# The factors of a gathered-row multiply: written to PSUM and read from there

**Profile.** The page is one execution under the profiler, slowest core; times in us unless marked ns, Lnnn a source line. Parts: engine busy times, 40 slices in busy tenths (PEclk is TensorE's granted clock), DMA queues, the critical chain, the costliest instruction groups (busy, mean ns, idle before and its releaser), DMA issues. The chain is left out here.

```text
span 3747.9 us, 77017 instructions
## 1 busy us (share of the span) xinstructions
PE 3250.7 (87%) x21109; PEld 2311.9 (62%) x21110; DVE 2582.1 (69%) x7162; ACT 1599.0 (43%) x2907; POOL 2241.6 (60%) x2109
## 2 busy tenths in 40 slices
PE   8937888889888888888898888884999999499998
PEld 4415666666666666666666666662444444288887
DVE  7936877787878788888788788775777777222222
ACT  1114444444444444444444444442666666222222
POOL 4527777777777777777777777760222222244443
PEclk9969999999999999999999999997999999799999
DMA  9965555555655555555555555563555554356664
GB/s 284 337 197 167 175 164 172 165 173 165 174 164 172 165 172 168 173 165 169 169 175 167 175 162 176 166 130 104 176 193 172 190 181 169 112 168 179 180 179 138
DMA packets 409424, 654.12 MB, mean 175 GB/s; under 512 B 110282, under 2 KB 295539, under 8 KB 409181
## 3 DMA queue, kind: packets, MB, share of 16 engines
q1 hardware_dynamic: 307965, 357.22, 30.4%
q0 software_dynamic: 101376, 296.04, 27.9%
HBM read 499.17 MB, written 156.73 MB: 175 GB/s over the span
## 5 line engine op out<-in xcount | busy, mean ns | idle before, releaser
L383 POOL DMA_INDIRECT xl<-xl_d,idx x1584 | 1765.1, 1114 | 491.7 <-issue 482.3
L552 ACT ACTIVATE s<-psz 128x512 f32<-128x512 f32 x792 | 474.7, 599 | 1173.4 <-PE pss L631 636.1
L614 PE MATMUL psz<-hotT,xrp 128*128 128x512 f32 x1584 | 585.2, 451 | 295.6 <-DMA xl<-xl_d,idx 270.0
L641 PE MATMUL psa<-px,hot 128*128 128x264 f32 x3168 | 804.6, 391 | 3.8 <-DVE px L534 3.8
L641 PEld LDWEIGHTS psa<-px,hot 128*128 128x128 f32 x3168 | 562.4, 191 | 73.2 <-DVE px L534 3.9
L614 PEld LDWEIGHTS psz<-hotT,xrp 128*128 128x128 f32 x1584 | 244.5, 195 | 418.8 <-issue 372.2
L616 PE MATMUL psz<-ident,xl 128*128 128x128 f32 x3168 | 494.6, 280 | 0.0
L616 PEld LDWEIGHTS psz<-ident,xl 128*128 128x128 f32 x3168 | 410.2, 145 | 113.2 <-issue 8.4
L534 DVE TENSOR_TENSOR px<-xl,px 128x1536 f32<-128x1536 f32 x264 | 450.8, 1746 | 0.4 <-ACT px L581 0.4
L1566 PE MATMUL x_psy<-wd,x_hT 128*128 x1680 | 399.1, 381 | 0.1
L1566 PEld LDWEIGHTS x_psy<-wd,x_hT 128*128 128x128 f32 x1680 | 304.4, 191 | 32.9 <-issue 0.5
(11 more groups left out here) (244 smaller groups left out, 4796.9 us busy)
## 6 DMA issues: line engine op xcount, KB each, us to landing
dstb<-dst_pad SPq DMA_DIRECT2D x132, 768.0 KB
H_d<-hrow SPq DMA_DIRECT2D x50, 1024.0 KB, 5.1
xl<-xl_d,idx POOLq DMA_INDIRECT x1584
st<-st_d SPq DMA_DIRECT2D x132, 136.0 KB
st_d<-new SPq DMA_DIRECT2D x132, 136.0 KB, 2.7
xrw<-xr_d SPq DMA_DIRECT2D x132, 128.0 KB
n_st<-st_d SPq DMA_DIRECT2D x25, 544.0 KB, 6.0
x_row<-routed_d SPq DMA_DIRECT2D x105, 129.0 KB, 2.9
```

The costliest lines, as they stand in the source:

```text
L383: pool.indirect_dma_start(xl[:, r, j, :], None, xl_d[:, :], bass.IndirectOffsetOnAxis(idx[:, r, j:j + 1], 0)).then_inc(xl_in[r][j // 4], 16)
L552: act.activation(s[:, h, 512 * g:512 * g + 512], psz[:, n % 3, :], ACT.Relu, scale=0.8).then_inc(s_made, 1)
L614: pe.matmul(psz[:, n % 3, :], xrp[:, r, part, P * h:P * h + P], hotT[:, r, 512 * g:512 * g + 512], start=part == 0, stop=False)
L641: last = pe.matmul(psa[:, 0:HEADS * HS], hot[:, qc, j, :].bitcast(F32), px[:, qc, j, :, :].rearrange("p h f -> p (h f)"), start=j == 0, st ...
```

**Timings so far.**

| what | before |
|---|---|
| median of 3 runs (lowest to highest) | 3754.09 us (3749.25 to 3761.0) |
| profiled execution, its own time | 3749.66 us |
| its span | 3747.9 us |
| mean granted TensorE clock | 0.951 of full speed |
| busy: PE / DVE / ACT / POOL | 87% / 69% / 43% / 60% of the span |
| one multiply L534 (two per block) | 1746 ns |
| one exponential L581 (one per block), 1000 to 1600 us | 389 ns |
| the transposes of the scores L664, each, 1000 to 1600 us | 273 ns |

**Task.**

```python
s = leaky_relu(x_l[src] + x_r[dst], 0.2)        # (edges, 8 heads, 32)
e = einsum('ehd,hd->eh', s, att)
m = segment_max(e, dst)
p = exp(e - m[dst])                              # (edges, 8)
denom = segment_sum(p, dst)
out = segment_sum((p / denom[dst])[:, :, None] * x_l[src], dst)
```

**Change tried.** The exponentials are computed twice. The first instruction writes them to 96 free columns of the PSUM tile `pse`, and the multiply reads them from there. The second writes them into the sums' columns of `px`, as before, and signals a semaphore of its own, for which the sums wait. Since the multiply now reads from the tile that takes the transposed scores, those transposes wait until the multiply of the block before has been done.

```diff
@@ edges
+        ps_p = pse[:, QB:QB + C * HEADS]; p_by_chunk = ps_p.rearrange("p (c h) -> p c h", h=HEADS)
@@ VectorE, slot
-                        dve.tensor_tensor(pv[:, :, :, 0:HD], xv, pv[:, :, :, HD:HS].to_broadcast([P, C // 2, HEADS, HD]), ALU.mult).then_inc(px_made, 1)
+                        dve.tensor_tensor(pv[:, :, :, 0:HD], xv, p_by_chunk[:, cs, :].unsqueeze(3).to_broadcast([P, C // 2, HEADS, HD]), ALU.mult).then_inc(px_made, 1)
@@ ScalarE, slot
                     act.wait_ge(dm_made, k)
-                    act.activation(px[:, qb, :, :, HD], dm[:], ACT.Exp).then_inc(p_made, 1)
+                    act.activation(ps_p, dm[:].rearrange("p c h -> p (c h)"), ACT.Exp).then_inc(p_made, 1)
+                    act.activation(px[:, qb, :, :, HD], dm[:], ACT.Exp).then_inc(denominators_made, 1)
@@ TensorE, sums
                             pe.wait_ge(px_made, 2 * (k - 2) + 1 + j // (C // 2))
+                            if j == 0:
+                                pe.wait_ge(denominators_made, k - 1)
@@ TensorE, slot, transposes of the scores
                         pe.wait_ge(d_made, k - 1)
+                        pe.wait_ge(px_made, 2 * (k - 1))
                     for j in range(QC):
                         last = pe.transpose(pse[:, P * j:P * j + P], e_hs[:, P * j:P * j + P], ident[:])
```

More of the change, by code:

```diff
@@ L247, in edges @@
         et_made = sem("et_made"); reset_made = sem("reset_made"); scanned = sem("scanned"); fm_made = sem("fm_made"); fmt_made = sem("fmt_made"); rh_made = sem("rh_made"); rl_made = sem("rl_made"); rest_step = sem("rest_step"); hotb_made = sem("hotb_made"); split_step = sem("split_step"); ml_made = sem("ml_made"); mback_made = sem("mback_made"); vsum_made = sem("vsum_made"); otb_copied = sem("otb_copied")
-        v_made = sem("v_made"); pen_made = sem("pen_made"); vs_made = sem("vs_made"); m_made = sem("m_made"); me_made = sem("me_made"); d_made = sem("d_made"); dm_made = sem("dm_made"); p_made = sem("p_made"); px_made = sem("px_made")
+        v_made = sem("v_made"); pen_made = sem("pen_made"); vs_made = sem("vs_made"); m_made = sem("m_made"); me_made = sem("me_made"); d_made = sem("d_made"); dm_made = sem("dm_made"); p_made = sem("p_made"); denominators_made = sem("denominators_made"); px_made = sem("px_made")
         a_made = sem("a_made"); mn_made = sem("mn_made"); dd_made = sem("dd_made"); ab_made = sem("ab_made"); new_part = sem("new_part"); t2_made = sem("t2_made"); new_made = sem("new_made")
```

**After the run.** Change in run time: -5.1%.

The changed kernel takes 3563.16 us (median of 4 runs, 3561.17 to 3565.43), against 3753.99 us before (4 runs). The ratio is 0.9486, with a 95% interval of 0.9468 to 0.9504: 5.1% faster.

A forecast was written before the change was run, and what follows sets the result against it. GpSimd's gathers were taken to bound the edge stage at 17.0 us a block; freeing them from the multiply gives 15.6, saving 1.4 us 132 times, 185 us. Predicted 3568 us, 3500 to 3650 in 8 of 10 cases.

The forecast's parts named there:

- GpSimd bounds the edge stage: Edge stage: gathers run back to back, 1765 us busy and 482 us between them, 17.0 us for each of 132 blocks.
- The operands, not a busy VectorE, hold the gather back: Gathers beside VectorE products: 1.29 us beside two SBUF tiles, 0.95 with a factor in PSUM; held until the instruction ends.
- The multiply does not get faster: VectorE's multiply: no gain from a PSUM factor, since products of one shape take 0.43 us either way.
- The multiply's share of the clashes is about 1.5 us a block: Gathers beside the multiply: about 1.5 (2.43 - 0.95) of 2.0 us a block lost to clashes; the rest stays.
- 15.6 us a block: 15.5 for GpSimd, and a little lost because TensorE is close behind: Edge stage after the change: GpSimd some 15.5 us a block, TensorE 15.0 without its wait for rows; 15.6 taken.
- 0.3 us more: Slower case: stretched multiply or late exponentials make VectorE and TensorE bound at over 17.0 us a block; 3795 us, chance 0.05.
- The second exponential and the transposes' wait are hidden: ScalarE, 43% busy, gains an exponential of about 0.39 us; transposes wait for the multiply; both should cost no time.

**Why the prediction was right.**

The main cause: the kernel became 5.1% faster (3753.99 to 3563.16 us) because GpSimd's 1584 gathers, which after the first of them wait for nothing through the edge stage and set its pace, are no longer held back by VectorE's multiply. A gather that starts while VectorE reads two SBUF tiles is held until that instruction ends; with the factors in PSUM the multiply reads only one. The gathers' busy time fell by 197 us (1765.1 to 1567.9), the span by 188.5. With everything of the change kept but the factors put into an SBUF tile of their own, the kernel took 3754.83 us (ratio 0.9993, interval 0.998 to 1.0007) and the mean gather 1117 ns, as before: the memory of that one operand is the whole gain.

The steps of the prediction, one by one:

- *GpSimd bounds the edge stage.* Right, before and after. The idle time before the gathers is 491.6 to 491.8 us in all five kernels run, some 0.30 us between two gathers, while the span follows their busy time. When the iota of the one-hot compares was put into PSUM as well, the gathers lost another 27.3 us and the time 27.4.
- *The operands, not a busy VectorE, hold the gather back.* Right. It was read from two products of one shape in the trace before: beside the one with two SBUF tiles (at 1208.10 us) a gather took 1.29 us, beside the one with a factor in PSUM 0.95. The pair was a thinner ground than it looks, because two compares started behind the first product while its gather was still running, and such compares lengthen gathers too (1.10 us in place of 0.95 beside one in the changed kernel):

```profile
1208.44 0.88 DVE L429 TENSOR_SCALAR hotT<-dstb,basep 128x512 fp32r<-128x512 int32 x2
```

  What settles it is the kernel with the factors in a separate SBUF tile. The Trainium skill says the same in "SBUF — State Buffer", section "Who interferes with whom": a VectorE instruction with two SBUF inputs contends with a GpSimd instruction that reads SBUF, through the read port that they share, and one with a single SBUF input outside the two-port modes does not. If the gather, whose indices lie in SBUF, counts as such an instruction, the move by that rule frees the gathers and a move within SBUF does nothing; the runs agree (990 ns with the factors in PSUM, 1117 ns in the separate SBUF tile). The runs show the holding, not the port.
- *The multiply does not get faster.* Right: 1742 ns after, 1746 before.
- *The multiply's share of the clashes is about 1.5 us a block.* The size is right: the gathers lost 197.2 us in 132 blocks, 1.49 us each. That one gather gave it (2.43 - 0.95) is luck. That gather was one of the longer kind, and the next one, beside the second multiply, was left out; the two errors cancel. In the trace before, the first multiply's gather takes 2.43 us in 48 blocks and about 1.82 in 81, on average 1.08 us too long, and the second multiply's gather takes about 1.36 in nearly all blocks, 0.41 us a block. A pair of the shorter kind, and the follower of the gather of 2.43 us:

```profile
1181.83 1.82 POOL L383 DMA_INDIRECT xl<-xl_d,idx  x1 [0.30 <-issue]
1183.95 1.37 POOL L383 DMA_INDIRECT xl<-xl_d,idx  x1 [0.30 <-issue]
...
1203.98 1.36 POOL L383 DMA_INDIRECT xl<-xl_d,idx  x1 [0.30 <-issue]
```

  So the shares do not simply add. With the first multiply reading PSUM and the second SBUF the gathers lost only 43.4 us against the kernel before, and the kernel took 3705.73 us: the second multiply alone brought back 1.17 of the 1.49 us.
- *15.6 us a block: 15.5 for GpSimd, and a little lost because TensorE is close behind.* The sum came out, the loss lies elsewhere. GpSimd's own part is 15.53 us a block (1567.9 us of gathers and 454.3 + 28.0 between them, over 132 blocks), as forecast. From block to block nothing is lost: between two gathers lie 0.30 us as before, and TensorE still stands 133.9 us waiting for rows, about 1.0 us a block. The small loss is at the stage's end: the last gather starts 198.3 us earlier, but TensorE is then 10 us further behind it (45.9 us against 35.5 from the last gather to the last product of the sums), where the forecast allowed 0.1 us a block, 13 us. Two of its sums are a microsecond off, which changes nothing: 132 times 1.4 us less than 3754 is 3569 us, not 3568, and 132 times 0.3 us more is 3794, not 3795.
- *The second exponential and the transposes' wait are hidden.* Right: the kernel that has both, with its factors in SBUF, takes as long as the one before (3754.83 us). The second exponential takes 372 ns and the first, now contiguous and in PSUM, 255 ns.

**What to carry to other kernels.**

Where GpSimd's indirect gathers set the pace, look in the timeline at what VectorE runs beside the long ones. If it reads two tiles in SBUF, moving the smaller operand to PSUM can free the gathers, even if the VectorE instruction gains nothing and ScalarE has to compute something twice; here 96 columns of PSUM and one exponential a block bought 191 us. Count what is held per instruction from its place beside the gathers, not from its length alone.

**What was not expected of the hardware.**

- Two equal instructions, one behind the other, cost the gathers not much more than one alone: the pair of multiplies that read SBUF 1.08 and 0.41 us a block, the second of them by itself 1.07. Beside the pair, in one block of the kernel with the factors in a separate SBUF tile, two gathers were lengthened by 0.88 and 0.42 us; beside the lone one, in one block, a single gather by 1.29.
- A held gather is not started anew: in the kernel whose second multiply alone reads two SBUF tiles, a gather started at 1215.53 beside that multiply, which ran from 1215.21 to 1216.96, and ended at 1217.77, 0.81 us after it, where an undisturbed one takes 0.95 in all. So about 0.14 us of its work was done before it was held. Over the five traces the held gathers end 0.82 us (median) after the instruction that held them.
- Two kinds of VectorE instruction that read only one wide tile, in SBUF, hold gathers too. In the changed kernel:

```profile
1100.20 0.48 DVE L430 TENSOR_SCALAR hotT<-dstb,basep 128x512 fp32r<-128x512 int32 x1
...
1100.39 1.10 POOL L384 DMA_INDIRECT xl<-xl_d,idx  x1 [0.30 <-issue]
...
1282.40 0.29 DVE L417 CAST xrp<-xrw 128x256 fp32r<-128x256 f32 x1
1282.47 1.04 POOL L384 DMA_INDIRECT xl<-xl_d,idx  x1 [0.30 <-issue]
```

  The first compares a tile with a single column, the second copies a tile to another type. Counted over the five traces, of the gathers that start well inside the instruction (0.06 us after its start or later, 0.14 us before its end or earlier) 616 of 619 are lengthened beside the first and 33 of 38 beside the second. Beside three kinds with an input in PSUM it is none: 0 of 925 for the multiply, 0 of 173 for the compares with their iota there, 0 of 354 for the scan. So what is left to gain in the changed kernel does not all lie in products of two SBUF tiles, and no run moved an operand of these two.
- TensorE's waits for rows cost more than their length: in the kernel before, after 2.8 us without work, its granted clock was 0.61 over the next 2.2 us. It did not set the time here, since the gathers did.
